# Steps placed in quarters of a head's slot, with new slot tables, in a fused four-layer kernel

**Trace summary.** How to read it: one execution, slowest core, us unless ns; L and a number is a source line. 1 busy time by engine, 2 the same in 40 slices (tenths; PEclk the granted TensorE clock), 3 DMA queues, 4 the chain that set the end, 5 groups by cost and what they waited for, 6 DMA issues and landing times.

```text
span 975.5 us, 18086 instructions
## 1 busy us (share of the span) xinstructions
PE 874.9 (90%) x5643; PEld 666.6 (68%) x5731; DVE 766.6 (79%) x2375; ACT 733.7 (75%) x1901; POOL 239.2 (25%) x237
## 2 busy tenths in 40 slices
PE   7675878998999989998999989998999989999988
PEld 6354555776777767776777767776777767767766
DVE  7467687888888888888887888888888888867532
ACT  3133777978789787978789787978789787978772
POOL 1133122222242223222232223222232223121000
PEclk9577888999999999999999999999999999999999
DMA  9815453543537254543537254544537254554500
GB/s 257 230 45 126 129 157 115 153 134 113 158 114 200 82 144 138 148 129 118 153 120 195 82 150 132 148 129 121 150 122 193 82 151 131 139 139 144 167 9 22
DMA packets 133081, 130.88 MB, mean 134 GB/s; under 512 B 18265, under 2 KB 123481, under 8 KB 132969
## 3 DMA queue, kind: packets, MB, share of 16 engines
q1 hardware_dynamic: 101072, 111.49, 40.2%
q10 hardware_dynamic: 31914, 18.23, 6.5%
HBM read 112.61 MB, written 17.07 MB: 133 GB/s over the span
## 4 chain that ended last, share of the span: by engine, by line
PE 53%; ACT 18%; DVE 17%; issue 8%; DMA 2%; POOL 2%; SPq 0%; ACTq 0%; DVEq 0%; POOLq 0%
PE ff_ps L1319 11%; PE PT_ps L1345 6%; ACT Pr L1042 5%; PE G L1115 4%; PE ff_ps L1300 4%; PE ctx_ps L1366 4%; PE scores_ps L1331 4%; PE G L1200 3%; ACT L1042 3%; DVE bias L904 3%; PE G L1123 3%; ACT tanh L1024 3%; ACT ffT L1028 2%; PE ff_ps L1286 2%; PE scores_ps L1328 2%
## 5 line engine op out<-in xcount | busy, mean ns | idle before, releaser
L1042 ACT ACTIVATE Pr<-bias,nmax 128x256 f32<-128x256 f32 x512 | 255.6, 505 | 57.9 <-DVE nmax L904 57.4
L904 DVE CUSTOM_DVE_ANT_0 bias<-scores_ps,bias 128x256 f32<-128x256 f32 x512 | 196.2, 420 | 83.9 <-issue 40.2
L1054 ACT ACTIVATE PT<-PT_ps 128x512 f32<-128x512 f32 x256 | 152.0, 594 | 65.6 <-PE PT_ps L1345 37.4
L1345 PE MATMUL PT_ps<-ident,Pr 128*128 128x128 f32 x1024 | 156.4, 275 | 9.7 <-ACT Pr L1042 9.5
L544 POOL TENSOR_TENSOR rstd<-var,half_neg 128x2 f32<-128x2 f32 (+1 forms) x64 | 40.5, 632 | 401.0 <-DVE var L669 244.6
L1345 PEld LDWEIGHTS PT_ps<-ident,Pr 128*128 128x128 f32 x1024 | 120.9, 141 | 17.5 <-ACT Pr L1042 13.8
L1300 PE MATMUL ff_ps<-ctxT,w 128*128 128x256 f32 x480 | 116.4, 385 | 16.1 <-ACT ffT L1028 15.8
L1319 PE MATMUL ff_ps<-w,ffT 128*128 128x256 f32 x480 | 114.3, 384 | 2.8 <-DVE ffT L883 2.8
L1300 PEld LDWEIGHTS ff_ps<-ctxT,w 128*128 128x128 f32 x480 | 86.4, 190 | 34.1 <-ACT ffT L1028 21.3
L1331 PE MATMUL scores_ps<-k_stack,q_stack 96*128 96x256 bf16 x512 | 99.4, 275 | 10.4 <-issue 3.4
L1042 ACT ACTIVATION_READ_ACCUMULATOR Pr<-bias,nmax 128x1 f32 x512 | 100.1, 195 | 0.0
(11 more groups left out here) (219 smaller groups left out, 1685.2 us busy)
## 6 DMA issues: line engine op xcount, KB each, us to landing
bias<-in_fside_Bx16xSxS_dram SPq DMA_DIRECT2D x256, 256.0 KB, 3.1
part_dram<-front ACTq DMA_DIRECT2D x32, 384.0 KB, 2.8
q_stack<-part_dram SPq DMA_DIRECT2D x32, 192.0 KB, 3.4
k_stack<-part_dram SPq DMA_DIRECT2D x32, 192.0 KB, 4.0
F<-in_x_dram SPq DMA_DIRECT2D x16, 256.0 KB, 3.8
ada<-rows_dram SPq DMA_DIRECT2D x16, 256.0 KB, 5.0
q_stack<-part_dram SPq DMA_DIRECT2D x32, 128.0 KB, 3.4
k_stack<-part_dram SPq DMA_DIRECT2D x32, 128.0 KB, 3.8
```

The costliest lines, as they stand in the source:

```text
L904: nc.vector.tensor_tensor_reduce(out=t, in0=SP_[:, n % 2, q * S:(q + 1) * S], in1=t, scale=-1.0, scalar=BIG, op0=ALU.add, op1=ALU.min, acc ...
L1042: ins = nc.scalar.activation(Pr[:, n % PR, q, :], bias[:, n // CH % RING, 2 * (n % CH) + q, :], ACT.Exp, bias=nmax[:, n, q:q + 1], scale=-1.0,
L1054: nc.scalar.activation(PT[:, m % BATCH, :, :].rearrange("p c q -> p (c q)"), TP[:, m % 2, :], ACT.Identity).then_inc(pt_ok, 1)
L1345: ins = pe.transpose(TP[:, m % 2, c * S + q * P:c * S + (q + 1) * P], Pr[:, m % PR, q, c * P:(c + 1) * P], ident[:, :])
```

**Timings so far.**

- median of 3 runs: 976.03 us
- span of the profiled execution: 975.5 us
- PE busy: 874.9 us (90%)
- DVE busy: 766.6 us (79%)
- ACT busy: 733.7 us (75%)
- POOL busy: 239.2 us (25%)
- chain that ended last: PE 53%, ACT 18%, DVE 17%, issue 8%, DMA 2%, POOL 2%

**Task.**

```python
def reference(x, ...):                       # x: 16 sequences of 256 x 256, float32
    x = _L0_cond_ref(x, ...)                 # f + df * dt, df from first and second differences; relu
    # adapter: gelu(x @ down), one of 16 expert matrices by id, @ up, + x, layer norm over a row
    x = _L1_cond_ref(x, ...)
    # film: silu(scale * LN(x) + shift) @ W_in, the same again @ W_out, + x; LN over a whole sequence
    x = _L2_cond_ref(x, ...)
    x = _L3_cond_ref(x, ...)
    return x

def _L3_cond_ref(src, src_mask, timestep, attention_bias, ...):
    x = _ln(src) * (1.0 + scale) + shift
    q, k, v = (x @ Wq + bq), (x @ Wk + bk), (x @ Wv + bv)       # 16 heads of 16
    scores = q @ k^T / 4 + attention_bias, -inf where src_mask
    x = x + softmax(scores) @ v @ Wo + bo
    h = _ln(x) * g2 + beta2
    return x + _gelu2(h @ W1 + b1) @ W2 + b2                    # hidden width 1024
```

**Patch.** A slot has four ticks, and a step of the tables may stand at any quarter. The parts of a head are registered by name, each with a tick of its own in HEAD_AT; all stand at tick 0 except the product of the probabilities with V, which stands at 0.25, behind the steps of the slot's first tick. All three tables have new numbers, for all engines but SyncE. No instruction is added or removed; what changes is the order in which four engines issue them.

```diff
 LAG_T, LAG_V = 2, 3
 SLOTS = HEADS
-AT = {"x4": (30, 40), "ctx_spread": (17, 39), "ctx": (20, 36), "ctx_scale": (20, 36), "wo": (21, 37), "x5": (21, 38),
-      "inv5": (30, 40), "hn": (22, 39), "hn_turn": (24, 40), "hT": (23, 40), "x5b": (31, 51),
-      "w1": ((25, 26, 28, 29), (41, 42, 43, 45)), "h1": ((25, 26, 28, 29), (41, 42, 43, 45)),
-      "ff": ((26, 28, 29, 30), (42, 43, 45, 46)), "w2": ((31, 33, 33, 34), (47, 48, 49, 51)), "out": (35, 51),
-      "store": (51, 51), "prods_p": (1, 14), "prods": (1, 13), "diffs": (2, 15), "edges": (3, 15), "l0": (4, 17),
-      "x1": (5, 18), "relu": (5, 18), "x1_turn": (6, 20), "x1T": (6, 20), "res1": (7, 29), "down": (8, 21),
-      "hid": (8, 21), "expert": (9, 22), "expT": (8, 21), "up": (9, 23), "xs": (9, 23), "inv0": (11, 31),
-      "x2": (10, 24), "stat0": (10, 25), "avg0": (11, 26), "var0": (11, 27), "inv1": (13, 32), "x2_turn": (12, 28),
-      "aff0": (12, 28), "x2b": (13, 35), "y0": (12, 28), "w_in": (13, 29), "z": (14, 31), "avg1": (16, 32),
-      "var1": (16, 32), "inv2": (16, 38), "aff1": (17, 33), "y1": (17, 33), "w_out": (19, 35), "x3": (19, 36),
-      "inv3": (27, 39), "xn3": (20, 37), "x3_turn": (21, 37), "x4T": (22, 37), "q": (24, 39), "qf": (23, 39),
-      "q_split": (25, 40), "q_out": (25, 42), "k": (25, 40), "kf": (25, 40), "k_split": (26, 41), "k_out": (26, 41),
-      "v": (28, 45), "V": (29, 46), "mask": (20, 2)}
-AT_FIRST = {"s_trig": (1, 1), "s_onehot": (2, 2), "s_grid": (1, 1), "s_h1": (2, 2), "s_h2": (4, 4), "s_h2t": (5, 5),
-            "s_sel": (2, 2), "s_cond": (8, 8), "s_condt": (10, 10), "s_mask": (18, 18), "s_rows": (15, 15),
-            "x4": (32, 43), "s_fill": (1, 1), "s_bq": (16, 16), "s_w2": (34, 34), "prods_p": (0, 11),
-            "prods": (2, 4), "diffs": (2, 12), "edges": (2, 13), "l0": (2, 18), "x1": (3, 17), "relu": (3, 14),
-            "x1_turn": (3, 20), "x1T": (6, 15), "res1": (0, 21), "down": (4, 20), "hid": (6, 15), "expert": (5, 20),
-            "expT": (7, 15), "up": (6, 21), "xs": (5, 19), "inv0": (1, 24), "x2": (8, 20), "stat0": (8, 21),
-            "avg0": (13, 24), "var0": (9, 28), "inv1": (8, 28), "x2_turn": (14, 28), "aff0": (10, 29),
-            "x2b": (4, 25), "y0": (7, 31), "w_in": (15, 29), "z": (12, 31), "avg1": (15, 33), "var1": (13, 32),
-            "inv2": (11, 35), "aff1": (13, 33), "y1": (7, 33), "w_out": (18, 35), "x3": (17, 36), "inv3": (15, 39),
-            "xn3": (17, 37), "x3_turn": (20, 37), "x4T": (20, 37), "q": (21, 38), "qf": (20, 38),
-            "q_split": (26, 40), "q_out": (21, 42), "k": (23, 40), "kf": (20, 40), "k_split": (26, 41),
-            "k_out": (29, 42), "v": (28, 45), "V": (30, 45)}
-AT_LAST = {"ctx_spread": (19, 39), "ctx": (20, 42), "ctx_scale": (20, 35), "wo": (21, 42), "x5": (21, 40),
-           "inv5": (30, 48), "hn": (23, 42), "hn_turn": (24, 46), "hT": (23, 38), "x5b": (46, 55),
-           "w1": ((25, 27, 28, 29), (48, 50, 50, 57)), "h1": ((25, 26, 28, 29), (39, 49, 53, 54)),
-           "ff": ((26, 28, 29, 30), (43, 56, 56, 58)), "w2": ((31, 38, 42, 45), (59, 59, 61, 63)), "out": (62, 66),
-           "store": (77, 78)}
+TICKS = 4
+HEAD_AT = {"scores": 0, "turn_p": 0, "times_v": 0.25, "finish_ctx": 0, "bias_and_max": 0, "copy_pt": 0, "exps": 0,
+           "masks": 0}
+AT = {"x4": (28.75, 45.25), "ctx_spread": (18, 36.25), "ctx": (19.75, 36.5), "ctx_scale": (19.25, 36.25),
+      "wo": (21, 38), "x5": (21.75, 38.75), "inv5": (26.5, 43), "hn": (22.5, 39.25), "hn_turn": (24, 40.75),
+      "hT": (23, 40.75), "x5b": (34.5, 49.25), "w1": ((25.25, 26.5, 28, 29), (41.75, 42.5, 43, 45.5)),
+      "h1": ((24.75, 26, 28, 28.75), (41.25, 42.75, 43.25, 44.25)),
+      "ff": ((25.5, 28.25, 28.5, 30.25), (42.5, 43.25, 44.75, 45.5)),
+      "w2": ((31, 32.5, 33, 35.25), (46.75, 47.25, 48, 51.5)), "out": (35.25, 51), "store": (39.25, 60.75),
+      "prods_p": (1.5, 14.5), "prods": (0.75, 13.75), "diffs": (2.75, 16), "edges": (2.75, 16.25), "l0": (4.75, 18.5),
+      "x1": (5.75, 18), "relu": (5.25, 18.75), "x1_turn": (7, 20.25), "x1T": (6.75, 20.25), "res1": (8.5, 24.75),
+      "down": (8.25, 21.5), "hid": (8, 20.5), "expert": (9.25, 22), "expT": (8.5, 21.5), "up": (9.25, 23.25),
+      "xs": (9.5, 23.25), "inv0": (12, 30), "x2": (10.75, 24.75), "stat0": (11, 25), "avg0": (11.25, 27.25),
+      "var0": (11.75, 27.25), "inv1": (12.25, 32.75), "x2_turn": (12.5, 28), "aff0": (12.5, 28.25), "x2b": (23, 36.5),
+      "y0": (11.5, 28.5), "w_in": (13.75, 30), "z": (14.5, 31.75), "avg1": (17, 32), "var1": (16.75, 32.75),
+      "inv2": (15, 35.5), "aff1": (17.75, 33.75), "y1": (17.25, 33.5), "w_out": (19.5, 35.75), "x3": (20, 36.5),
+      "inv3": (23.5, 37), "xn3": (22.25, 37), "x3_turn": (23.75, 38), "x4T": (22.75, 37.5), "q": (24.25, 39.5),
+      "qf": (23, 39.25), "q_split": (25.25, 40), "q_out": (25, 42.5), "k": (26, 40.75), "kf": (25, 40.5),
+      "k_split": (26, 41.5), "k_out": (26, 41.25), "v": (28.75, 45.75), "V": (30.75, 45), "mask": (20, 2)}
+AT_FIRST = {"s_trig": (0, 0), "s_onehot": (1.5, 1.5), "s_grid": (0.25, 0.25), "s_h1": (0.25, 0.25),
+            "s_h2": (5.5, 5.5), "s_h2t": (7, 7), "s_sel": (0.25, 0.25), "s_cond": (7.5, 7.5), "s_condt": (8.5, 8.5),
+            "s_mask": (19.75, 19.75), "s_rows": (14.75, 14.75), "x4": (25.75, 39.25), "s_fill": (9, 9),
+            "s_bq": (10.25, 10.25), "s_w2": (34.25, 34.25), "prods_p": (0, 10), "prods": (2, 4.5),
+            "diffs": (3.5, 9.5), "edges": (3.5, 11), "l0": (2.5, 16.25), "x1": (5, 20.5), "relu": (2.25, 14),
+            "x1_turn": (2.5, 17.5), "x1T": (3, 14.5), "res1": (7.5, 16.5), "down": (3.75, 18), "hid": (6.25, 15.5),
+            "expert": (6.5, 19.25), "expT": (7.5, 17), "up": (7, 20), "xs": (6, 22.75), "inv0": (11, 21),
+            "x2": (7, 23.25), "stat0": (7.75, 27), "avg0": (8.5, 23.75), "var0": (8, 28.5), "inv1": (11.25, 21.5),
+            "x2_turn": (11, 26.5), "aff0": (8.75, 29.5), "x2b": (11.75, 27.5), "y0": (7.5, 28.25), "w_in": (13, 27.5),
+            "z": (11.5, 30.25), "avg1": (14.25, 30), "var1": (13.25, 31.25), "inv2": (15.75, 33.75),
+            "aff1": (17.75, 32.75), "y1": (9.75, 32), "w_out": (17.25, 35.5), "x3": (20.5, 36.25),
+            "inv3": (19.75, 33.75), "xn3": (20.75, 36.5), "x3_turn": (20.75, 37), "x4T": (19, 37), "q": (22, 39.5),
+            "qf": (19.25, 39.75), "q_split": (26.5, 40.75), "q_out": (25, 40.75), "k": (22.75, 41),
+            "kf": (24.75, 40.5), "k_split": (27.75, 41.25), "k_out": (25.25, 41), "v": (24.75, 42.75), "V": (30, 44)}
+AT_LAST = {"ctx_spread": (20.25, 52.75), "ctx": (20.25, 37), "ctx_scale": (20.25, 42), "wo": (21.5, 41.25),
+           "x5": (21.25, 42), "inv5": (22, 55.5), "hn": (22.5, 49.75), "hn_turn": (23.75, 51.5), "hT": (23.25, 34.5),
+           "x5b": (30.5, 73.25), "w1": ((24.25, 26, 27.25, 29), (54.5, 56.75, 58, 60.25)),
+           "h1": ((24, 25.25, 27.75, 29.5), (34.5, 35, 44.5, 45.25)),
+           "ff": ((26.75, 26.75, 28.75, 30.25), (60.75, 65, 67.75, 71)),
+           "w2": ((31, 34.25, 47.25, 47.5), (59, 61.25, 68.25, 77)), "out": (54.75, 76), "store": (57.25, 63)}
 SP_AT = {"front": (0, 7), "stacks": (1, 2, 9, 11), "mask": 6, "rows": (12, 3)}
...
-        def run(eng, head, front, back):
-
-
+        def ticks(count):
+            return [n / TICKS for n in range(count * TICKS)]
+
+        def run(eng, heads, front, back):
+
+            def head(j, n, with_back):
+                for name, part in heads.items():
+                    if n % 1 == HEAD_AT[name]:
+                        part(j, int(n), with_back)
 
             def turn(j, first=False, second=False, last=False):
-                for n in range(SLOTS):
+                for n in ticks(SLOTS):
                     head(j, n, not first)
                     if not first and not second:
                         back(j - 2, n + 2 * SLOTS)
@@ -370,14 +385,14 @@
                     if not last:
                         front(j + 1, n)
 
-            for n in range(SLOTS):
+            for n in ticks(SLOTS):
                 front(0, n)
             turn(0, first=True)
...
-            run(pool, head, front, back)
+            run(pool, {"masks": masks}, front, back)
...
-            run(dve, head, front, back)
+            run(dve, {"finish_ctx": finish_ctx, "bias_and_max": bias_and_max}, front, back)
...
-            run(act, head, front, back)
+            run(act, {"copy_pt": copy_pt, "exps": exps}, front, back)
...
-            run(pe, head, front, back)
+            run(pe, {"scores": scores, "turn_p": turn_p, "times_v": times_v}, front, back)
```

More of the change, by code:

```diff
@@ L379, in run @@
             turn(PAIRS - 1, last=True)
-            for n in range(END):
+            for n in ticks(END):
                 head(PAIRS - 1, n + HEADS, True)
@@ L610, in back, with masks @@
                     nc.gpsimd.tensor_tensor(x5b[:, half, :], x5[:, half, :], bc(b2[:, :], 2), ALU.add).then_inc(x5b_ok, 1)
-            def head(j, n, with_back):
+            def masks(j, n, with_back):
```

(45 more changed lines are left out.)

**After the run.** Run time went down by 3.2%.

The changed kernel takes 943.31 us (median of 4 runs, 941.49 to 946.93) against 975.86 us before, a ratio of 0.9677 with a 95% interval of 0.9651 to 0.9702. The span of the profiled execution falls from 975.5 to 939.7 us; for the changed kernel this is the fastest of its four runs, so the spans differ by 35.8 us where the medians differ by 32.6 us.

What follows compares the result with a forecast made beforehand. The prediction took TensorE to bound the kernel, so only waits could go. The collision's 0.9 us x 8 = 7 us, with the other terms put either way, led to 968 us, range 954 to 983 us.

Steps and rivals of the forecast that it cites:

- The bound on the gain: Middle pairs: TensorE's idle time, 6.8 us per pair, caps what a new order can win, about 48 us over seven.
- the finer places and the later product with V: Finer places for the other steps and the later product with V in each pair: 0 to 1 us, either way.
- The named collision: VectorE's normalisation ahead of feed-forward waits behind GpSimd's x4; moving the second sequence's x4 saves 0.9 us per pair, 7 us.
- the first sequence's collision: Nothing stands between the first sequence's inverse root (26.5) and x4 (28.75), so VectorE's wait there was expected to stay.
- the start and end tables: New tables for the start and end of the program: a few us, either way, with no row giving them.
- The rival: New orders of four engines bring in-order queue waits, 1 us per pair beyond savings, about 984 us; chance of slower 0.24.

**Why the direction was right and the size wrong.**

**The direction was right and the time wrong.** I forecast 968 us, within 954 to 983 us; it is 943.31 us, 33 us faster than before where the sum gave 7 us and the forecast 8.

**The bound on the gain held.** I took TensorE's idle time, 6.8 us in a stretch of 104 us, as all that a new order could win in a middle pair, the steady stretch of the program in which one pair of sequences has its 32 heads. Such a pair is longer than that stretch, 109.6 us with 6.9 us idle, which leaves the bound as it was; a middle pair won 4.0 us. Across the orders run here, the time of a middle pair follows TensorE's waits. The list leaves out short waits, so a difference of 0.3 us in it, as between the first two rows, says nothing:

| order of the engines | TensorE's listed waits, us per pair | middle pair, us |
|---|---|---|
| changed, first pair's old table | 3.6 | 105.6 |
| changed kernel | 3.9 | 105.6 |
| changed, GpSimd's old slots | 4.2 | 106.6 |
| before, GpSimd's new slots | 5.7 | 109.3 |
| changed, product with V at tick 0 | 6.1 | 109.4 |
| kernel before | 6.3 | 109.6 |
| changed, ScalarE's old slots | 8.2 | 111.6 |
| before, product with V at tick 0.25 | 10.4 | 116.1 |

**The failed step: the finer places and the later product with V, put at 0 to 1 us per pair either way.** They are the main cause. In the middle pairs they carry 3.0 us of the 4.0 us, what is left when the 1.0 us of GpSimd's slots is taken off, and neither part does it alone. With all new tables but the product with V back at tick 0 a middle pair took 109.4 us and the kernel 970.34 us, next to the old 109.6 us; with the later product alone it took 116.1 us and the kernel 1020.07 us; with both 105.6 us and 943.31 us. TensorE issues its matmuls in one order, so a matmul that isn't ready holds up those behind it, here by 1.27 us at one place. With the new tables and tick 0 it stood at the product with V for 10.4 us in three pairs, waiting for ScalarE's copies; with tick 0.25 ready matmuls, such as those of k, stand ahead of it, and 2.5 us are left. With the old tables the steps ahead of a later product were feed-forward matmuls that wait for ScalarE, and ScalarE's next copy waited for that product: two engines stood for each other, 2.33 and 3.17 us at one place. The steps on ScalarE had to move as well: with ScalarE's old order alone in the changed kernel a middle pair took 111.6 us.

The Trainium skill says in Perfetto Trace Analysis, section Tensor Engine Instruction (MATMUL, LD_WEIGHTS), that ScalarE, VectorE and GpSimd are strict FIFOs (first in, first out), while TensorE has a limited reorder, which can pull weight loads ahead of matmuls. The traces agree: with the product at tick 0 the k matmuls, free to run, stay behind it for 1.27 us.

**The named collision was seen rightly, and its worth fits partly by luck.** I had named VectorE's normalisation passes ahead of the feed-forward layer: they stood, 1388 ns each, through two long GpSimd passes that make x4, the attention layer's input. Moving x4 away was to bring 0.9 us per pair. With GpSimd's old slots alone in the changed kernel the passes took 1140 ns and a middle pair 1.0 us more, 6.1 us over six pairs; that edit moves all eleven GpSimd steps, not x4 alone. With GpSimd's new slots alone in the kernel before they fell to 900 ns, and the kernel took 977.68 us, no faster than before: a middle pair won 0.3 us, and TensorE's wait moved from the normalisation to the scaled context, the input of the output projection. I also expected the first sequence's collision to stay in full, so that 1.8 us of VectorE per pair would go; 2.9 us went (four passes, from 1388 to 651 ns). The first sequence's x4 now starts 0.75 us behind the inverse root that releases the passes and not at once, and its two passes took 1.69 us against 2.70 us before; the second sequence's two took 0.74 us.

The Trainium skill says in SBUF — State Buffer, section Who interferes with whom, that a tensor_scalar pass of VectorE in its two-port mode and a GpSimd pass share one port pair, and the later one blocks until the other is through. The traces agree: two passes took 0.74 us with GpSimd idle, and 2.70 us beside two GpSimd passes of 1.27 us.

**The first table was sized too loosely.** I put the start and end tables at a few us either way. With the first pair's old table put back the kernel took 948.22 against 943.31 us, 4.9 us more; in the two traces the first pair took 6.1 us more, and the start 1.0 us more, which shows nothing, as the start took 92.0 to 97.9 us in four kernels with the same first table. The last heads and the end moved by 0.8 us.

**The rival did not occur as a whole, and did in parts.** I feared new waits from new orders, at 984 us. Orders that don't fit each other do just that: 984.83 us with ScalarE's old order in the changed kernel, next to my figure by chance, and 1020.07 us with the later product in the old tables.

**Open.** TensorE's and VectorE's new orders were not tried alone, so the 3.0 us isn't split between the engines. The new order was not tried in whole slots either, so it isn't shown that the gain needs quarters beyond the one of the product with V. In the start and the first pair, 11.2 us of the span, order and granted clock weren't separated.

**What to carry to other kernels.**

Where one engine is busy for over nine tenths of a stage and its instructions are issued in one order, read which of its instructions wait and what ready work could stand ahead of each: here the place of one product was worth 3.8 us per pair. Judge such places together, never one at a time: the same move cost 6.5 us per pair with the old tables. Work taken off an engine beside the bound pays only if the bound engine's next wait doesn't take its place: GpSimd's new slots won 1.0 us per pair in the new order and 0.3 us in the old.

**What I had not expected.**

- A quarter of a slot for one step, the product with V, with no work added, moved the time by 27 us one way (943.31 to 970.34 us) and by 44 us the other (975.77 to 1020.07 us).
- While the normalisation fell from 1388 to 651 ns, VectorE's pass ahead of the second feed-forward product (`ffT<-tanh,ffT`) rose from 745 to 894 ns. GpSimd's slots aren't the reason: the pass took 904 ns with GpSimd's old slots in the changed kernel and 747 ns with its new slots in the kernel before, so the rise goes with the other engines' orders. VectorE's busy time over five middle pairs still fell from 471.06 to 457.75 us.
